# Multi-query attention with two heads in the halves of the partitions, four score banks, and all normalisation on VectorE

## What was changed

- For a pair of heads the queries' high parts lie in one tile, head 2p in partitions 0 to 63 and head 2p + 1 in 64 to 127, and their low parts in another. The scores of a head are three products of height 64 (low x high, high x low, high x high) in place of two of height 128; the products of the two heads alternate.
- The query weights are no longer doubled: one product of 128 columns makes the queries of two heads.
- ScalarE copies the high part (256 wide) and VectorE subtracts to get the low part straight from PSUM. GpSimd no longer takes part in that.
- There are four score banks, two for each pair of heads; one bank each is left for the queries and for the value products.
- ScalarE copies all transposes and the output product out of PSUM.
- The output projection and its norm come one iteration later; the inputs and the projected heads have two buffers. The rows of the stage are loaded in five parts, the first of one batch.

```diff
-        qst = [sb(f"qst{n}", [P, AH * SEQ], F32R) for n in range(2)]
+        q_hi = sb("q_hi", [P, PAIRS, SEQ], F32R)
+        q_lo = sb("q_lo", [P, PAIRS, SEQ], F32R)
...
-        sp_ = [pb(f"s{n}") for n in range(2)]
+        sp_ = [[pb(f"s{n}{m}") for m in range(2)] for n in range(2)]
         ptp = pb("ptp")
-        ovp = [pb(f"ov{n}") for n in range(2)]
-        qp = [pb(f"q{n}") for n in range(2)]
+        ovp = pb("ov")
+        qp = pb("q")
         misc = pb("misc")
...
-            def lower_queries(b, p, buf):
-
-                pool.wait_ge(S.q_hi, due(nq(b, p)))
-                low = qst[buf][0:AD, 2 * p * SEQ:(2 * p + 2) * SEQ]
-                pool.tensor_tensor(low, q_all[p % 2][:, :], low.bitcast(F32), ALU.subtract).then_inc(S.q, 1)
...
-                act.activation(qst[buf][:, 2 * p * SEQ:(2 * p + 2) * SEQ], qp[p % 2][:, :], ACT.Copy)
-                act.wait_ge(S.q, due(nq(b, p) - 2))
-                act.activation(q_all[p % 2][:, :], qp[p % 2][0:AD, :], ACT.Copy).then_inc(S.q_hi, 1)
+                act.activation(q_hi[:, p, :], qp[:, 0:SEQ], ACT.Copy).then_inc(S.q_hi, 1)
...
             def iteration(i, par):
...
+                for j in range(PAIRS):
+                    if j == 0 and ok(i - 2):
+                        take_output(i - 2)
+                    if j == 1 and ok(i + 1):
+                        take_input(i + 1, 1 - par)
+                    if j == 2 and ok(i + 1):
+                        take_keys(i + 1, 1 - par)
+                    b, p = last_pair(i, j)
+                    if ok(b):
+                        take_transposes(b, p, 0)
+                    off, q = QUERY_SLOTS[j]
+                    if ok(i + off):
+                        upper_queries(i + off, q)
+                    for m in range(2):
+                        if ok(i):
+                            exponentials(i, j, m)
+                    if ok(b):
+                        take_transposes(b, p, 1)
+                    b, p = value_pair(i, j)
+                    if ok(b):
+                        take_pair(b, p, par if j >= 2 else 1 - par)
             run(act, iteration)
...
+            def lower_queries(b, p):
+                dve.wait_ge(S.q_hi, due(np_(b, p)))
+                dve.tensor_tensor(q_lo[:, p, :], qp[:, 0:SEQ], q_hi[:, p, :].bitcast(F32), ALU.subtract).then_inc(S.q, 1)
...
+                for j in range(PAIRS):
+                    for m in range(2):
+                        if ok(i):
+                            maximum(i, j, m)
+                    off, q = QUERY_SLOTS[j]
+                    if ok(i + off):
+                        lower_queries(i + off, q)
+                    if j == 2 and ok(i + 1):
+                        lower_keys(i + 1, 1 - par)
+                    for m in range(2):
+                        if ok(i):
+                            probabilities(i, j, m)
...
                 for t in range(KT):
-                    q = qst[buf][:, h * SEQ + t * P:h * SEQ + (t + 1) * P]
-                    out = sp_[s][:, t * SEQ:(t + 1) * SEQ]
-                    pe.matmul(out, q, k_lo[buf][:, :], start=(t == 0), stop=False, skip_group_check=True)
-                    ins = pe.matmul(out, q, k_hi[buf][:, :], start=False, stop=(t == KT - 1),
-                                    skip_group_check=True)
-                ins.then_inc(S.s_full[s], 1)
...
+                    for r, (q, k) in enumerate(((q_lo, k_hi[buf]), (q_hi, k_lo[buf]), (q_hi, k_hi[buf]))):
+                        for m in range(2):
+                            rows = slice(AD * m, AD * (m + 1))
+                            ins = pe.matmul(sp_[p % 2][m][:, t * SEQ:(t + 1) * SEQ], q[rows, p, t * P:(t + 1) * P],
+                                            k[rows, :], start=(t == 0 and r == 0), stop=(t == KT - 1 and r == 2),
+                                            skip_group_check=True)
+                            if t == KT - 1 and r == 2:
+                                ins.then_inc(S.s_full[m], 1)
...
             def iteration(i, par):
...
+                        scores(i, j, par)
+                    b, p = last_pair(i, j)
+                    if ok(b):
+                        transposes(b, p, 0)
+                    off, q = QUERY_SLOTS[j]
+                    if ok(i + off):
+                        queries(i + off, q, (par + off) % 2)
+                    c, v = value_pair(i, j)
+                    if ok(c):
+                        value_products(c, v, par if j >= 2 else 1 - par)
+                    if ok(b):
+                        transposes(b, p, 1)
...
```

More of the change, by code:

```diff
@@ L1153 @@
 PR4 = 4
[L1154 to L1161, removed]
+LOADS = 5
+LOAD_BATCHES = (1, 3, 4, 4, 4)
+QUERY_SLOTS = {2: (1, 0), 3: (1, 1), 0: (0, 2), 1: (0, 3)}
+MISC_ORDER = (("xt", 1), ("kv", 1), ("wo", -1))
 class MqaSems:
@@ L1181, in __init__ @@
         self.q = sem("mqa_q")
[L1183 to L1192, removed]
+        self.s_full = [sem(f"mqa_s_full{m}") for m in range(2)]
+        self.mx = [sem(f"mqa_mx{m}") for m in range(2)]
+        self.exp = [sem(f"mqa_exp{m}") for m in range(2)]
+        self.pt_full = [sem(f"mqa_pt_full{m}") for m in range(2)]
+        self.pt_sb = [sem(f"mqa_pt_sb{m}") for m in range(2)]
+        self.ov_full = sem("mqa_ov_full")
+        self.ov_sb = sem("mqa_ov_sb")
+        self.rec = [sem(f"mqa_rec{m}") for m in range(2)]
+        self.pn = [sem(f"mqa_pn{m}") for m in range(2)]
         self.o_bn = sem("mqa_o_bn")
@@ L1217, in mqa_phase @@
         xn = sb("xn", [P, KT, D])
-        xT = sb("xT", [D, SEQ])
+        xT = [sb(f"xT{n}", [D, SEQ]) for n in range(2)]
         k_hi = [sb(f"k_hi{n}", [P, SEQ], F32R) for n in range(2)]
@@ L1230, in mqa_phase @@
         pt = sb("pt", [P, PR4, KT, SEQ])
-        oT = sb("oT", [P, PAIRS, SEQ])
+        oT = [sb(f"oT{n}", [P, PAIRS, SEQ]) for n in range(2)]
         o_sb = sb("o_sb", [P, KT, D])
@@ L1253, in n, with np_ @@
             return b + 1
-        def nh(b, h):
-            return b * (AH // 2) + (h // 2 + 1)
-        def nq(b, p):
+        def np_(b, p):
             return b * PAIRS + (p + 1)
[L1262 to L1275, removed]
         def run(eng, iteration):
@@ L1287, in run, with last_pair, value_pair @@
                 iteration(i, i % 2)
[L1289 to L1297, removed]
+        def last_pair(i, j):
+            return (i, j - 1) if j else (i - 1, PAIRS - 1)
+        def value_pair(i, j):
+            return (i, j - 2) if j >= 2 else (i - 1, j + PAIRS - 2)
         @block.sync
@@ L1301, in _ @@
             tokens = T.middle[:, :].rearrange("(t p) d -> p t d", p=P)
+            to = 0
             for part in range(LOADS):
-                at = slice(part * NT // LOADS, (part + 1) * NT // LOADS)
+                at = slice(to, to + LOAD_BATCHES[part] * KT)
+                to = at.stop
                 sp.dma_start(X[:, :].rearrange("p (t d) -> p t d", d=D)[:, at, :], tokens[:, at, :])\
@@ L1364, in _, with exponentials @@
         def _(act):
[L1365 to L1371, removed]
+            def exponentials(b, p, m):
+                h = 2 * p + m
+                act.wait_ge(S.mx[m], due(np_(b, p)))
+                act.wait_ge(S.pt_full[m], due(np_(b, p) - 2))
@@ L1392, in iteration @@
-            def iteration(i, par):
[L1393 to L1423, removed]
-                            .then_inc(S.k_hi, 1)
-                        act.activation(vals[buf][:, :, :].rearrange("p k d -> p (k d)"),
-                                       misc[:, SEQ:SEQ + KT * AD], ACT.Copy).then_inc(S.vals, 1)
@@ new lines, in take_pair, with take_input @@
+            def take_pair(b, p, buf):
+                act.wait_ge(S.ov_full, due(np_(b, p)))
+                act.wait_ge(S.turn["wo"], due(n(b - 2)))
+                act.activation(oT[buf][:, p, :], ovp[:, 0:SEQ], ACT.Copy).then_inc(S.ov_sb, 1)
+            def take_input(b, buf):
+                act.wait_ge(S.turn["xt"], due(n(b)))
+                act.wait_ge(S.q_ready, due(np_(b - 2, PAIRS - 1)))
+                act.activation(xT[buf][:, :], misc[:, 0:SEQ], ACT.Identity, scale=T.norm_w[:, 0:1],
+                               bias=T.norm_b[:, 0:1]).then_inc(S.taken["xt"], 1)
@@ L1432, in row_stats @@
                 if is_int(b) and b < 2:
-                    for part in LOADED_FOR[b]:
+                    for part in ((0,), range(1, LOADS))[b]:
                         dve.wait_ge(S.load[part], 16)
@@ L1527, in _, with scores, transposes @@
         def _(pe):
-            def scores(b, h, buf):
-                s = h % 2
-                pe.wait_ge(S.q, due(nq(b, h // 2)))
-                if h == 0:
+            def scores(b, p, buf):
+                pe.wait_ge(S.q, due(np_(b, p)))
+                if p == 0:
                     pe.wait_ge(S.taken["kv"], due(n(b)))
-                pe.wait_ge(S.exp[s], due(nh(b, h) - 1))
+                for m in range(2):
+                    pe.wait_ge(S.exp[m], due(np_(b, p) - 2))
                 for t in range(KT):
```

(88 more changed lines are left out.)

151 lines of the change are left out of this document (59 added, 92 removed).

## What the kernel has to compute

```python
x = x + 0.5 * ffn(layernorm(x))
x = x + attn(layernorm(x))
x = x + 0.5 * ffn(layernorm(x))

def attn(x, Wq, Wkv, Wo, norm_w, norm_b, out_norm_w, out_norm_b):   # 8 heads of 64, one key/value head
    xn = layer_norm(x, norm_w, norm_b)
    q, kv = xn @ Wq, xn @ Wkv
    k, v = kv[..., :64], kv[..., 64:]
    q = heads(q) * 64 ** -0.5
    sim = einsum('bhid,bjd->bhij', q, k)
    out = einsum('bhij,bjd->bhid', softmax(sim), v)
    return layer_norm(merge(out) @ Wo, out_norm_w, out_norm_b)
```

## Where the time went without the edit

| | before |
|---|---|
| median of 3 runs, us | 1317.56 (1315.38 to 1326.54) |
| the profiled execution's own time, us | 1335.96 |
| its span, us | 1334.2 |
| multi-query stage in the trace | first normalised rows at 498.5 us, last exponentials at 840.0 us |
| busy in 600 to 680 us: TensorE, weight loads | 70.65, 54.64 us |
| busy in 600 to 680 us: VectorE, ScalarE, GpSimd | 73.64, 58.84, 36.72 us |
| granted TensorE clock there | 1.00 |
| busy over the span: TensorE, VectorE, ScalarE, GpSimd | 84%, 65%, 52%, 54% |

### One profiled run, no edit

The page is one execution under the profiler, slowest core; times in us unless marked ns, Lnnn a source line. Parts: engine busy times, 40 slices in busy tenths (PEclk is TensorE's granted clock), DMA queues, the critical chain, the costliest instruction groups (busy, mean ns, idle before and its releaser), DMA issues. The chain is left out here.

```text
span 1334.2 us, 27733 instructions
## 1 busy us (share of the span) xinstructions
PE 1114.5 (84%) x8968; PEld 793.7 (59%) x8968; DVE 861.2 (65%) x2332; ACT 689.0 (52%) x1877; POOL 718.7 (54%) x1269
## 2 busy tenths in 40 slices
PE   3899999999739928888989889479999999982995
PEld 2566666666527717676767667346666666651674
DVE  4677677777324427999898998356877777732343
ACT  4256555566512207777777777224756556651221
POOL 6467767775514433434353443345777777652254
PEclk9689889989759969999999999756999899965998
DMA  5343342332144530000000000022232332301561
GB/s 143 89 113 117 94 127 69 74 84 59 39 174 171 205 83 5 1 1 0 0 0 0 0 1 1 0 64 66 67 91 59 78 91 62 88 27 69 213 224 68
DMA packets 52313, 97.29 MB, mean 73 GB/s; under 512 B 5664, under 2 KB 35816, under 8 KB 52192
## 3 DMA queue, kind: packets, MB, share of 16 engines
q1 hardware_dynamic: 45280, 77.53, 20.9%
q0 software_dynamic: 6912, 18.24, 3.7%
HBM read 36.49 MB, written 25.03 MB: 46 GB/s over the span
## 5 line engine op out<-in xcount | busy, mean ns | idle before, releaser
L502 ACT ACTIVATE mla_pr<-mla_st 128x512 f32<-128x512 f32 x384 | 207.4, 592 | 167.8 <-PE mla_st L840 167.4
L661 DVE TENSOR_REDUCE mla_mx<-mla_mxp 128x2 f32<-128x512 f32 (+1 forms) x384 | 246.5, 683 | 71.6 <-PE mla_mxp L864 68.6
L433 POOL TENSOR_SCALAR_AFFINE_SELECT mla_pr<-mla_pr 128x256 f32<-128x256 f32 (+1 forms) x384 | 180.3, 485 | 139.4 <-ACT mla_pr L502 134.4
L852 PE MATMUL mla_mxp<-neg,ident_bf 128*128 128x256 bf16 (+1 forms) x384 | 113.7, 349 | 20.1 <-DVE mla_mx L661 19.2
L1373 ACT ACTIVATE mqa_pr<-mqa_s,mqa_nmax 128x256 f32<-128x256 f32 x256 | 118.5, 472 | 12.9 <-DVE mqa_nmax L1457 11.7
L864 PE MATMUL mla_mxp<-stack 60*128 60x256 f32 (+1 forms) x1024 | 120.9, 340 | 0.0
L886 PE MATMUL mla_ov<-mla_pr,va 128*32 128x256 f32 (+1 forms) x2048 | 113.6, 370 | 4.5 <-POOL mla_pr L433 4.4
L864 PEld LDWEIGHTS mla_mxp<-stack 60*128 60x128 f32 x1024 | 82.8, 214 | 56.3 <-issue 48.4
L1466 DVE TENSOR_SCALAR mqa_pr<-mqa_pr,mqa_recs 128x256 f32<-128x256 f32 x256 | 112.1, 479 | 4.5
L1550 PE MATMUL mqa_ptp<-ident,mqa_pr 128*128 128x128 f32 x512 | 81.1, 281 | 36.8 <-DVE mqa_pt L1297 31.3
L840 PE MATMUL mla_st<-stack 62*128 62x256 f32 (+1 forms) x1024 | 101.2, 300 | 6.3 <-ACT mla_pr L502 6.3
(11 more groups left out here) (183 smaller groups left out, 2514.0 us busy)
## 6 DMA issues: line engine op xcount, KB each, us to landing
stack<-mla_parts SPq DMA_DIRECT2D x128, 256.0 KB, 4.5
moe_rows<-sorted_rows SPq DMA_DIRECT2D x22, 784.0 KB, 4.5
moe_w<-in_experts SPq DMA_DIRECT2D x22, 578.0 KB, 5.5
sorted_rows<-spare SPq DMA_DIRECT2D x8, 784.0 KB, 3.5
X<-middle SPq DMA_DIRECT2D x4, 512.0 KB, 6.0
sorted_rows<-mla_rows,mla_pos POOLq DMA_INDIRECT x64, 2.7
weights<-in_weights SPq DMA_DIRECT2D x1, 867.5 KB, 11.1
middle<-moe_o,moe_rows POOLq DMA_INDIRECT x44, 3.3
```

The source lines that it names most:

```text
L433: ins = pool.affine_select(out=view, in_=view, compare_op=ALU.is_ge, fill=0.0, base=0, pattern=[[0, heads], [1, P]], channel_multiplier=-1)
L502: act.activation(pr[:, 2 * v + half, :], st[half][:, :], ACT.Exp, scale=MSCALE)\
L661: dve.tensor_reduce(mx[b % 2][:, t, half * HH + h:half * HH + h + heads], heads_of(mxp[half], v), AX.X, ALU.max, negate=True).then_inc(S.m ...
L852: pe.matmul(heads_of(mxp[half], v)[:, :, t * P:(t + 1) * P], T.ident_bf[:, :], T.neg[:, 0:heads, :], start=True, stop=False, skip_group_ch ...
```

## Timing with the edit

Change in run time: -4.4%.

| | before | after |
|---|---|---|
| median, us (4 runs each) | 1321.20 (1315.38 to 1326.54) | 1262.96 (1259.53 to 1266.62) |
| the profiled execution's own time, us | 1335.96 | 1259.53 |
| its span, us | 1334.2 | 1257.8 |
| rows of the stage asked for, first maximum, last maximum, last sum of the stage starts, us | 492.1, 508.8, 838.1, 852.4 | 484.9, 498.8, 771.8, 786.3 |
| from first to last maximum, us | 329.3 | 273.0 |

The kernel is faster: the ratio to the kernel before is 0.956, with a 95% interval of 0.950 to 0.962. The forecast was 1269 us.

The account below looks back on a forecast made before the run. VectorE was taken to bound the multi-query stage: a batch falls from 21.3 to 18.2 us, 3.1 us less, times 16 = 50 us, less some 2 us at the end; 1317.6 - 48 = 1269 us, range 1248 to 1298 us.

Parts of the forecast that it names:

- the first step of the argument: Multi-query stage: VectorE, busy 73.6 of 80 us or 19.6 us of a 21.3 us batch, comes nearest to full and bounds it.
- VectorE bounds the old stage, and GpSimd's operation stretches its normalisations from 0.62 to 0.92 us: Multi-query stage: VectorE is the bound; a normalisation pair takes 0.62 us alone, 1.09 beside GpSimd's query subtraction, 0.92 over the stage.
- 0.3 us on eight pairs, of which I count 2.0 us a batch; the rest of VectorE's work, -1.4 us; 16.2 us busy: VectorE, per batch: shorter normalisations save 2.0 of 2.4 us, copies removed and low parts added net -1.4 us, leaving about 16.2.
- ScalarE near 15.5 us, as before: ScalarE, per batch: query copies lost and transpose and output copies gained leave its work near 15.5 us.
- TensorE: I count no loss: TensorE, per batch: 48 narrower score products instead of 32, half the query products, head pairs overlapping at least partly; no loss.
- Both engines near 16 us, feeding each other, with 2 us of waits: 18.2 us a batch: VectorE and ScalarE, per batch: near 16 us each plus 2 us of waits gives 18.2 us, 3.1 us less.
- Four score banks let scores run ahead: Score products in the multi-query stage: four banks let them run ahead; no separate size given.
- The output is finished one batch later, which costs some 2 us: End of the multi-query stage: finishing the output one batch later adds some 2 us.
- The rival: Score products don't overlap, TensorE waits behind one transpose bank: 22 us a batch, about 1330 us; slower by over 1%: 0.05.

## Looking back

### Why the prediction was right, and what it had wrong

The forecast was 1269 us and the kernel took 1262.96; of 58 us gained, 48 were forecast. The direction, the size and the first step of the argument hold. The account of what bounds the new stage does not.

**The main cause.** The stage, from its first row maximum to its last, fell from 329.3 to 273.0 us, and the largest single part is that GpSimd no longer holds up VectorE: with nothing but GpSimd's query subtraction taken out of the old kernel, this stretch fell to 302.8 us and the kernel from 1319.19 to 1299.06 us. That is 26.5 of the 56.3 us. The other 30 us come from what the change does together: less TensorE work, 2.7 us in a batch (1.7 us by half the query products, 1.0 us by sharing slots between two heads), and an order in pairs of heads with four score banks and ScalarE copying the transposes. The runs don't divide these exactly, because each part's worth depends on the others: half the query products gave nothing in the old kernel and are worth 22.3 us in the new one.

**"VectorE bounds the old stage, and GpSimd's operation stretches its normalisations from 0.62 to 0.92 us."** Right. In the middle of the new stage all pairs take 0.62 us. The Trainium skill, GPSIMD Engine Reference, Key points, states that GpSimd shares its SBUF interfaces with VectorE, with contention for VectorE instructions in a two-port mode or with two SBUF inputs. This trace agrees: the SBUF-to-SBUF multiplications were stretched, up to 1.58 us a pair beside 0.62, and the maxima read from PSUM were not, 0.67 to 0.68 us even where GpSimd's subtraction ran beside them. Whether the multiplications ran in such a mode no run shows.

**"0.3 us on eight pairs, of which I count 2.0 us a batch; the rest of VectorE's work, -1.4 us; 16.2 us busy."** Mis-sized by 1.1 us. VectorE measured 15.1 us a batch in the middle of the stage (0.87 of 17.4 us), from 19.6 (0.92 of 21.3 us). The forecast kept back 0.4 us for GpSimd's layer-norm operations. They do stretch pairs that they overlap: with the subtraction alone taken out, a pair took 0.69 us in the mean, for 11 of 83 still overlapped one and took 1.04 us or more. But in the new order no pair of 92 overlaps one, so the whole 2.4 us came back. 0.9 us more came from the normalisation of the input, which GpSimd had stretched in the same way (813 ns, now 340 ns, two a batch) and which stood in no term.

**"ScalarE near 15.5 us, as before."** Right: 15.7 before and 15.2 after.

**"TensorE: I count no loss."** This step failed, though in the safe direction. TensorE's saving was a part of the gain, and TensorE is the nearest limit of the new stage, busy in 78.8 of 80 us. With the query product of each pair made twice, which puts back 1.7 us in a batch, the stretch went from 273.0 to 295.3 us and the kernel took 1289.99 us. With the products of the two heads no longer alternating, so that twelve take 9 slots in place of 6, it was 287.3 us. In the old kernel the same saving was hidden: half the query products alone gave 1330.68 us beside 1326.83, no difference. A lower granted clock is not the reason: that run's clock dipped in its stage, but at the upper level, between the dips, eight maxima took 21.3 us (from 705.8 to 727.1 us), as in the kernel before. Once GpSimd was quiet the saving gave 7.8 us of the stretch (302.8 to 295.0), with no difference between the medians.

**"Both engines near 16 us, feeding each other, with 2 us of waits: 18.2 us a batch."** The batch took 17.4 us, and VectorE is idle for 17.4 - 15.1 = 2.3 us of it, close to the guess. So the batch is 0.8 us shorter than forecast, with VectorE's own work 1.1 us less and its waits 0.3 us more. But that a sum from VectorE's work and its waits came near is partly luck, for TensorE, busy for 17.1 of the 17.4 us, had no term in it. And a lighter VectorE doesn't by itself make a shorter batch. In the old per-head order, with GpSimd quiet and half the query products, moving VectorE's copies of the transposes to ScalarE, which in return made no second copy of the queries, made the stretch longer, from 295.0 to 311.0 us, with TensorE, VectorE and ScalarE busy in 73, 59 and 62 of 80 us: each waited for another. The medians point the same way, 1299.04 and 1310.13 us, but from different sets of runs. In the order of pairs ScalarE does the same copies and the stretch is 273.0 us. Putting the copies of the even heads back on VectorE there cost 14.1 us.

**"Four score banks let scores run ahead."** Right but small: with two banks, each pair of heads waiting for the exponentials of the last, the stretch was 282.2 us, 9.2 more.

**"The output is finished one batch later, which costs some 2 us."** Wrong: from the last maximum to the start of the stage's last sum it is 14.5 us, 14.3 before. And at the start the first maximum comes 13.9 us after the rows were asked for, 16.7 before. 1.8 us of that lie before the first statistics of the rows (2.3 us after the request, 4.1 before), which fits a first load of one batch alone, though no run tested it by itself. These two together are 2.6 us gained where 2 us of loss were counted.

**The rival**, that half-height products don't overlap and the kernel takes 1330 us, failed at its first condition: two of them start together every 0.12 us.

Undone one at a time in the new kernel, the parts cost 22.3 us (query products doubled), 14.3 us (halves not alternating), 14.1 us (even heads' copies on VectorE), 9.2 us (two banks) and 6.8 us (an idle GpSimd operation of the old size, which by its timing stretches pairs far less than the old one did). Their sum, 66.7 us, is more than the 56.3 us of the whole, so they can't be added up: TensorE, VectorE and ScalarE are busy in 79, 69 and 70 of 80 us, and what is put on any of them shows in part. What stays open is how the 22 us between the old order (295.0 us, half the query products, GpSimd quiet) and the new kernel divide between shared score slots, the four banks and the pairs themselves; pairs of heads with nothing else changed were not tried.

### What to carry to other kernels

When three engines are all at 75 to 90% of a stage, look for the operation that stretches another engine's work without being on the path, and look at when it runs as well as how long: here GpSimd's operations stretched every pair of multiplications that they overlapped by more than 0.2 us, 38 of 75, and nearly half of the gain was to take the largest of them away. Then count the next engine as well, for a saving there is hidden until the first limit falls (half the query products: nothing before, 22 us after). Moving work off the busiest engine can lose time when the engines hand over one small piece at a time. That two heads in each step cure this, because each engine has something to do while the other one is served, fits the traces but was not tested by itself.

### What the runs showed of the hardware that was not expected

- How much GpSimd stretches VectorE hangs on how far they overlap. A pair of normalisations (0.62 us alone) took 1.05 to 1.13 us where the 64 x 512 subtraction overlapped it by 0.65 to 0.7 us, 1.57 us where by 1.15 us, and 0.62 us, with one of 0.66, where a like operation overlapped it by 0.2 us or less. Operations of 128 x 2 on GpSimd, up to 0.83 us long, didn't stretch it (0.61 to 0.63 us). GpSimd's own 64 x 512 operation took 1.27 us in both kernels.
- Half-height products overlap even where neighbours use the same half: in groups of six and six, three of the first head's and three of the second's shared slots, the fourth to sixth with the seventh to ninth, so three places apart in the order.
- In the run whose copies of the transposes were all on ScalarE in the old order, the exponentials took 513 ns in the mean, beside 471 in the kernel before, and the maxima 688 beside 675:

```profile
L1374 ACT ACTIVATE mqa_pr<-mqa_s,mqa_nmax 128x256 f32<-128x256 f32 x160 | 77.3, 513 | 0.0
L1456 DVE TENSOR_REDUCE mqa_nmax<-mqa_s 128x2 f32<-128x512 f32 x80 | 55.1, 688 | 18.8 <-PE mqa_s L1532 18.5
```

  Both read PSUM. What stretches them was not tested.
- With half the query products in the old kernel the granted clock of TensorE in the window was 0.94 with 68.4 of 80 us busy, while the kernel before had 1.00 with 70.7 of 80. The trace is one execution, but over the whole kernel all ten runs had 0.870 to 0.890, and the thirteen of the kernel before, in the same set, 0.883 to 0.906. So TensorE did less and was granted a lower clock. The cause was not tested.
